# Dealing the tiles of each table from six runs of a sorted list, with both experts' blocks fetched on change

**Profile.** How to read it: one execution, slowest core, us unless ns; L and a number is a source line. 1 busy time by engine, 2 the same in 40 slices (tenths; PEclk the granted TensorE clock), 3 DMA queues, 4 the chain that set the end, 5 groups by cost and what they waited for, 6 DMA issues and landing times.

```text
span 776.0 us, 27287 instructions
## 1 busy us (share of the span) xinstructions
PE 654.3 (84%) x9263; PEld 610.5 (79%) x9263; DVE 572.6 (74%) x1774; ACT 523.1 (67%) x1078; POOL 392.9 (51%) x494
## 2 busy tenths in 40 slices
PE   1858343599999979999988966889999999999994
PEld 1644133488999978999878866879999999999994
DVE  5688951499866697789788945657777777778874
ACT  3863562277656666667777645658888888888883
POOL 3177770125656423477754434445454554554752
PEclk9967556699999999999999989999999999999998
DMA  9993386945887986999998599899989999899860
GB/s 271 265 241 144 135 231 203 303 120 160 273 261 230 246 254 173 303 276 295 326 385 297 184 262 321 331 368 332 333 312 380 309 398 354 284 382 405 321 190 0
DMA packets 133025, 210.67 MB, mean 271 GB/s; under 512 B 28940, under 2 KB 92061, under 8 KB 132816
## 3 DMA queue, kind: packets, MB, share of 16 engines
q1 hardware_dynamic: 114832, 189.00, 74.0%
q0 software_dynamic: 16000, 20.61, 10.0%
q10 hardware_dynamic: 2112, 0.03, 0.2%
HBM read 206.52 MB, written 32.75 MB: 308 GB/s over the span
## 4 chain that ended last, share of the span: by engine, by line
PE 40%; SPq 6%; DVE 6%; DMA 4%; issue 4%; ACT 1%; POOL 0%; POOLq 0%; DVEq 0%; ACTq 0%
PE bank L1152 6%; PE bank L1151 6%; PE bank L1153 6%; PE bank L1168 6%; PE bank L1167 5%; PE bank L1166 5%; DMA stage<-w_blocks 3%; SPq L353 2%; SPq L534 2%; DVE split_w L1638 1%; PE bank L1162 1%; PE bank L1068 1%; SPq L492 1%; PE bank L989 1%; SPq L489 1%
## 5 line engine op out<-in xcount | busy, mean ns | idle before, releaser
L841 ACT ACTIVATE pay<-bank 128x512 f32<-128x512 f32 x312 | 187.3, 600 | 143.5 <-PE bank L1153 142.1
L667 POOL DMA_INDIRECT out<-pay x156 | 169.8, 1089 | 223.9 <-DVE pay L1649 105.3
L1638 DVE SCALAR_TENSOR_TENSOR split_w<-pay,split_w 128x512 f16<-128x512 f32 x312 | 214.2, 692 | 69.4 <-ACT split_w L846 61.8
L846 ACT ACTIVATE split_w<-pay 128x512 f16<-128x512 f32 x312 | 194.5, 624 | 0.0
L628 POOL DMA_INDIRECT pay_rows<-pay,slot x128 | 131.7, 1029 | 45.9 <-issue 36.3
L1151 PE MATMUL bank<-pay,stage 128*128 128x128 f16 x728 | 135.5, 221 | 11.6 <-DMA stage<-w_blocks 11.0
L1152 PE MATMUL bank<-pay,stage 128*128 128x128 f16 x728 | 135.8, 223 | 0.0
L1153 PE MATMUL bank<-pay,stage 128*128 128x128 f16 x728 | 135.0, 220 | 0.0
L1167 PE MATMUL bank<-stage,split_w 128*128 128x128 f16 x728 | 134.0, 222 | 0.0
L1168 PE MATMUL bank<-stage,split_w 128*128 128x128 f16 x728 | 134.0, 222 | 0.0
L1166 PE MATMUL bank<-stage,split_w 128*128 128x128 f16 x728 | 133.9, 221 | 0.0
(11 more groups left out here) (231 smaller groups left out, 1658.3 us busy)
## 6 DMA issues: line engine op xcount, KB each, us to landing
stage<-w_blocks SPq DMA_DIRECT2D x182, 544.0 KB
split_w<-w_blocks SPq DMA_DIRECT2D x130, 544.0 KB
pay<-pay_rows SPq DMA_DIRECT2D x158, 66.5 KB
w_blocks<-split_w SPq DMA_DIRECT2D x8, 512.0 KB
pay<-in_x SPq DMA_DIRECT2D x2, 1280.0 KB, 9.5
out<-pay POOLq DMA_INDIRECT x156
stage<-in_L_ffn_W SPq DMA_DIRECT2D x1, 2048.0 KB
stage<-in_L_ffn_W SPq DMA_DIRECT2D x4, 512.0 KB, 10.7
```

Source lines behind the costliest of these rows:

```text
L667: nc.gpsimd.indirect_dma_start(out=out_rows, out_offset=bass.IndirectOffsetOnAxis(ap=prow[s][:, TOKEN:TOKEN + 1].bitcast(I32), axis=0), in ...
L841: nc.scalar.activation(hid[v % 4], hid_bank[v % 3][:, :], ACT.Gelu, scale=1.0 / S4096).then_inc(gelu_ready, 1)
L846: nc.scalar.activation(hh[v % 4], hid[v % 4], ACT.Copy, scale=S64).then_inc(high_ready, 1)
L1638: V.scalar_tensor_tensor(out=hl[v % 4], in0=hid[v % 4], scalar=S64, in1=hh[v % 4], op0=ALU.mult, op1=ALU.subtract).then_inc(split_ready, 1)
```

**Old kernel.**

| | before |
|---|---|
| time, median of 3 runs | 783.06 us (782.53 to 783.4) |
| profiled execution | 778.18 us, span 776.0 us |
| TensorE (PE) busy | 654.3 us (84%) |
| VectorE (DVE) busy | 572.6 us (74%) |
| ScalarE (ACT) busy | 523.1 us (67%) |
| GpSimd (POOL) busy | 392.9 us (51%) |
| HBM read, written | 206.52 MB, 32.75 MB |
| weight block transfers issued or skipped | 312, 544.0 KB each |

**Computes.**

```python
def graph(x, adj, W1, b1, W2, b2, fusion_w):        # x: (128, 128, 128), five node groups of 25, 9, 7, 6, 6
    for g, idx in enumerate(GROUPS):
        h = graph_conv(x[:, idx], adj[:, idx][:, :, idx], W1[g], b1[g])
        out_g = graph_conv(h, adj[:, idx][:, :, idx], W2[g], b2[g])
        fused = fused.at[:, idx, :].add(softmax(fusion_w)[g] * out_g)

def ffn(x, Wr, br, ln_g, ln_b, W1, b1, W2, b2):     # 16384 tokens, D 128, 8 experts, H 512, top 2
    top_p, top_idx = top_k(softmax(x @ Wr + br), 2)
    xe = layernorm(x) * ln_g[e] + ln_b[e]
    y[e] = gelu(xe @ W1[e] + b1[e]) @ W2[e] + b2[e]
    return sum of the two chosen y, weighted by top_p / sum(top_p)

x = x + graph(layernorm(x), adj, ...)
x = x + ffn(layernorm(x), ...)
```

**Patch.** The tables hold 24, 24, 24 and 84 tiles instead of 28, 24, 20 and 84, and the chunks' sizes follow. In a table, slot k takes the k-th sixth of the sorted list: step 6i + k gets list entry k * (n / 6) + i. A step has a fifth entry, and each of the two blocks is fetched only if it differs from the one in its buffer. The first weights of tiles 1 and 2 and the load of chunk 4 move into the tile loop, behind the rows of tiles 2 to 4. The normalised graph input is written contiguously over the rows of chunk 4 (which are loaded later), and its token numbers are written at tile 1.

```diff
-CH = 24
-CHUNKS = [(25, 16), (41, 20), (61, 20), (81, 24), (105, 23), (15, 10), (0, 15)]
-WIDTH = [16, 24, 24, 24, 24, 16, 16]
+CH = 28
+CHUNKS = [(25, 16), (41, 18), (59, 17), (76, 24), (100, 28), (15, 10), (0, 15)]
+WIDTH = [18, 18, 18, 24, 28, 18, 18]
...
-XG_PARTS = sum(len(r) for r in GROUPS) + 1
-STAGES = [(2, 0, 28), (3, 28, 52), (4, 52, PHASE), (NC - 1, PHASE, TILES + AHEAD)]
+XG_PARTS = sum(len(r) for r in GROUPS)
+STAGES = [(2, 0, 24), (3, 24, 48), (4, 48, PHASE), (NC - 1, PHASE, TILES + AHEAD)]
...
-NODES_AT = {7 + k: range(81 + 2 * k, 83 + 2 * k) for k in range(12)}
-NODES_AT.update({29 + k: range(105 + 3 * k, min(108 + 3 * k, 128)) for k in range(8)})
-NODES_AT.update({37 + k: range(15 + 2 * k, 17 + 2 * k) for k in range(3)})
-NODES_AT.update({40 + k: range(21 + k, 22 + k) for k in range(4)})
-NODES_AT.update({END + 10 + k: range(k, k + 1) for k in range(15)})
+NODES_AT = {7 + k: range(76 + 2 * k, 78 + 2 * k) for k in range(12)}
+NODES_AT.update({29 + k: range(100 + 3 * k, min(103 + 3 * k, 128)) for k in range(10)})
+NODES_AT.update({39 + k: range(15 + 2 * k, 17 + 2 * k) for k in range(5)})
+NODES_AT.update({END + 10 + k: range(3 * k // 2, min(3 * (k + 1) // 2, 15)) for k in range(10)})
...
-        def xn(a, b):
-            if b <= low_nodes:
-                return pay[:, CHUNKS[EARLYC][0] + a:CHUNKS[EARLYC][0] + b, 0:D]
-            return gpost[:, 0, a - low_nodes:b - low_nodes, :]
+        last_rows = slice(CHUNKS[EARLYC][0], sum(CHUNKS[EARLYC]))
+        xn = pay[:, last_rows, :].rearrange("p n r -> p (n r)")[:, 0:NG * D]
...
             def write_x(g):
                 to = 0
                 for first, count in GROUPS[g]:
-                    for a, b in ((first, min(first + count, low_nodes)), (max(first, low_nodes), first + count)):
-                        if a < b:
-                            sp.dma_start(xg_dram[g][:, to * D:(to + b - a) * D].rearrange("b (i d) -> b i d", d=D),
-                                         xn(a, b)).then_inc(xg_out, 16)
-                            to += b - a
+                    sp.dma_start(xg_dram[g][:, to * D:(to + count) * D], xn[:, first * D:(first + count) * D]).then_inc(xg_out, 16)
+                    to += count
...
-            def load_weights(a, b, changed, k):
-                sp.dma_start(wbuf[2 * k], w_dram[bass.ds(a, 128), :], cond=changed).then_inc(in_wa[k], 16)
-                sp.dma_start(wbuf[2 * k + 1], w_dram[bass.ds(b, 128), :]).then_inc(in_wb[k], 16)
+            def load_weights(a, b, new_a, new_b, k):
+                sp.dma_start(wbuf[2 * k], w_dram[bass.ds(a, 128), :], cond=new_a).then_inc(in_wa[k], 16)
+                sp.dma_start(wbuf[2 * k + 1], w_dram[bass.ds(b, 128), :], cond=new_b).then_inc(in_wb[k], 16)
...
             for t in range(AHEAD):
                 load_row(load_step(t)[0], t, None)
-            for t in range(1, SLOTS // 2):
-                first_weights(t)
-            load_chunk(4)
             for t in range(PHASE):
...
-                place, a, b, changed = load_step(t + AHEAD)
+                place, a, b, new_a, new_b = load_step(t + AHEAD)
                 load_row(place, (t + AHEAD) % RING, (t + AHEAD) // RING if t + AHEAD >= RING else None)
+                if t + 1 < SLOTS // 2:
+                    first_weights(t + 1)
+                if t == SLOTS // 2 - 1:
+                    load_chunk(4)
                 if t >= SLOTS // 2:
...
-                (tline[:, :], [[1, TABLE]], 0, 0), (vrow[:, 2, :], [[REGION, PAIRS]], -2 * DUMMY, 0),
+                (tline[:, 0:FEW], [[1, FEW // SLOTS], [FEW // SLOTS, SLOTS]], 0, 0),
+                (tline[:, FEW:FEW + MANY], [[1, MANY // SLOTS], [MANY // SLOTS, SLOTS]], 0, 0),
+                (tline[:, FEW + MANY:FEW + MANY + AHEAD], [[1, AHEAD]], MANY, 0), (vrow[:, 2, :], [[REGION, PAIRS]], -2 * DUMMY, 0),
...
             for t in range(PHASE):
+                if t == 1:
+                    pool.wait_ge(xg_out, 16 * XG_PARTS)
+                    nc.gpsimd.iota(tokens[:, last_rows], pattern=[[1, CHUNKS[EARLYC][1]], [0, 1]], base=last_rows.start,
+                                   channel_multiplier=N)
...
-                V.tensor_tensor(steps[:, t0 + fresh + AHEAD:e1 + AHEAD, 3], tfirst[:, t0 + fresh:e1],
-                                tfirst[:, t0 + fresh - SLOTS:e1 - SLOTS], ALU.not_equal).then_inc(table_ready, 1)
+                for k in range(2):
...
+                    last = V.tensor_tensor(steps[:, t0 + fresh + AHEAD:e1 + AHEAD, 3 + k], tfirst[:, k, t0 + fresh:e1],
+                                           tfirst[:, k, t0 + fresh - SLOTS:e1 - SLOTS], ALU.not_equal)
+                last.then_inc(table_ready, 1)
```

More of the change, by code:

```diff
@@ L93 @@
 SLOTS = 6
+FEW, MANY = STAGES[0][2], TILES - PHASE
 BLOCK = 4 * H + D
@@ L138, in build @@
         gpost = sb("gpost", [128, 2, 4, D])
-        stat = sb("stat", [128, NG, 6])
+        stat = sb("stat", [128, CH, 6])
         ln = sb("ln", [128, 2, 6, CH])
@@ L169, in build @@
         tri = sb("tri", [PAIRS, PAIRS])
-        tline = sb("tline", [PAIRS, TABLE])
-        inpair = sb("inpair", [PAIRS, TABLE])
+        tline = sb("tline", [PAIRS, STAGES[0][2] + TABLE - PHASE])
+        inpair = sb("inpair", [PAIRS, TABLE - PHASE])
         ahead = scratch[0:PAIRS, 0:TABLE]
@@ L175, in build @@
         tint = sb("tint", [PAIRS, 2], I32)
[L176 to L179, removed]
+        tfirst = sb("tfirst", [1, 2, TABLE])
+        trest = scratch[0:1, TABLE:2 * TABLE]
+        steps = sb("steps", [1, TABLE, 5], I32)
+        padrow = sb("padrow", [1, 1, PAIRS])
         padint = sb("padint", [1, PAIRS], I32)
@@ L197, in build @@
         pick64 = bd[:, :, :, :].rearrange("p a k n -> p (a k n)")[0:E, 0:E * D]
-        low_nodes = CHUNKS[EARLYC][1]
         adjs = zs[:, :, :].rearrange("p a n -> p (a n)")[:, 0:NG * NG]
@@ L204, in build @@
         assert OFF2[5] + 2 * D + 1 <= 4 * 4 * max(ROWS)
-        def xn(a, b):
-            if b <= low_nodes:
-                return pay[:, CHUNKS[EARLYC][0] + a:CHUNKS[EARLYC][0] + b, 0:D]
-            return gpost[:, 0, a - low_nodes:b - low_nodes, :]
+        last_rows = slice(CHUNKS[EARLYC][0], sum(CHUNKS[EARLYC]))
+        xn = pay[:, last_rows, :].rearrange("p n r -> p (n r)")[:, 0:NG * D]
+        tokens = pay[:, :, TOKEN:TOKEN + 1].bitcast(I32)
         lng = sb("lng", [128, E])
@@ L489, in load_row @@
                 sp.dma_start(prow[s], pay_dram[bass.ds(r, 128), :]).then_inc(in_tile[s], 16)
-            def load_weights(a, b, changed, k):
-                sp.dma_start(wbuf[2 * k], w_dram[bass.ds(a, 128), :], cond=changed).then_inc(in_wa[k], 16)
-                sp.dma_start(wbuf[2 * k + 1], w_dram[bass.ds(b, 128), :]).then_inc(in_wb[k], 16)
+            def load_weights(a, b, new_a, new_b, k):
+                sp.dma_start(wbuf[2 * k], w_dram[bass.ds(a, 128), :], cond=new_a).then_inc(in_wa[k], 16)
+                sp.dma_start(wbuf[2 * k + 1], w_dram[bass.ds(b, 128), :], cond=new_b).then_inc(in_wb[k], 16)
             def load_step(r):
-                place, a, b, changed = load_values(steps[0:1, bass.ds(r, 1), :].rearrange("p t k -> p (t k)"),
+                place, a, b, new_a, new_b = load_values(steps[0:1, bass.ds(r, 1), :].rearrange("p t k -> p (t k)"),
                                                    mybir.EngineType.SP, DUMMY * 128)
@@ L500, in load_step @@
                         nc.s_assert_within(b, 0, (E - 1) * 128, skip_runtime_bounds_check_because=why),
-                        nc.s_assert_within(changed, 0, 1, skip_runtime_bounds_check_because=why))
+                        nc.s_assert_within(new_a, 0, 1, skip_runtime_bounds_check_because=why),
+                        nc.s_assert_within(new_b, 0, 1, skip_runtime_bounds_check_because=why))
             def first_weights(t):
-                _, a, b, changed = load_step(t + AHEAD)
-                load_weights(a, b, changed, t)
+                _, a, b, new_a, new_b = load_step(t + AHEAD)
+                load_weights(a, b, new_a, new_b, t)
             sp.wait_ge(w_out, 16 * (E + 2))
@@ L546, in _ @@
                         sp.wait_ge(e_ready, 2 * t - 5)
-                    load_weights(a, b, changed, t % SLOTS)
+                    load_weights(a, b, new_a, new_b, t % SLOTS)
             with sp.Fori(PHASE // RING, TILES // RING) as i:
                 for s in range(RING):
-                    place, a, b, changed = load_step(i * RING + (s + AHEAD))
+                    place, a, b, new_a, new_b = load_step(i * RING + (s + AHEAD))
                     load_row(place, (s + AHEAD) % RING, i + (s + AHEAD) // RING)
                     sp.wait_ge(e_ready, i * UNITS + (2 * s - 5))
-                    load_weights(a, b, changed, s % SLOTS)
+                    load_weights(a, b, new_a, new_b, s % SLOTS)
             for s in range(RING):
@@ L593, in _ @@
                                         base=SIZE[g] - 1, pattern=[[SIZE[g], BATCHES[g]]], channel_multiplier=-1)
```

(39 more changed lines are left out.)

**Outcome.** The edit saved 1.7% of the run time.

| | before | after |
|---|---|---|
| time, median | 782.79 us (782.17 to 783.4, 4 runs) | 768.88 us (768.36 to 770.16, 4 runs) |
| profiled execution | 778.18 us, span 776.0 us | 768.71 us, span 767.0 us |
| bytes moved | 210.67 MB | 128.78 MB |
| TensorE busy | 654.3 us | 655.4 us |

The ratio is 0.9825, with a 95% interval of 0.9808 to 0.9842: the kernel is 13.9 us faster by the medians.

A forecast was written before the change was run, and what follows sets the result against it. The prediction took two stretches as limited by transfers rather than TensorE, with TensorE fully busy after 550 us. It summed 10 + 3 - 2 + 19 - 3 = 27 us, so 783 - 27 = 756 us, range 744 to 770 us.

The forecast's parts named there:

- Early order: At the loop's start, rows of tiles 2 to 4 ahead of chunk 4's load save TensorE one early wait, about 10 us.
- Smaller gate and long packets: Before the tiles start, five fewer scattered nodes and graph input leaving in long packets gain an estimated 3 us more.
- Weights of tile 3 behind the larger chunk: At the loop's start, tile 3's weights now follow the larger chunk 4, taking 2 us off the gain.
- Half the weight bytes: In TensorE's later idle 26 us, halved block traffic returns 14.5 us of weight waits, plus 4.5 us of the rest: 19 us.
- the last chunk's nodes, scattered sooner: In TensorE's later idle time, earlier scatters account partly for 4.5 us of the expected 19 us.
- One more register read: On SyncE's queue, one more read per tile, a new cost listed with chunk 4's later ranking, 3 us in the sum.
- Later ranking of chunk 4: Chunk 4's ranking ends two tiles later than before, just where TensorE wants it, an estimated 3 us of cost.

**Why the prediction was right, and where it was wrong.**

The forecast was 756 us, 27 us of gain, from early waits and from fewer weight bytes. The measured gain was 13.9 us, 768.88 us, half of that. It lies inside the range of 744 to 770 us, but only just, and that is owed to the width of the range: the larger term of the sum failed. "By the ratios" below means the difference of two ratios to the kernel before, times 783 us.

**The main cause of the outcome is the earlier start of the tile loop, not the dealt tables or the fetches on change.** With the tables sorted again, the second expert's block always fetched and the step back at four entries, while the chunk sizes, the order of the node scatters, the early order and the contiguous input stayed changed, the kernel took 761.23 us, a ratio of 0.9758 to before (0.9707 to 0.9809), against 0.9825 (0.9808 to 0.9842) of the whole change. In its trace tile 4 began 19.9 us earlier than before, and the last tile 18.2 us. So the rest of the change gains about 19 us (2.42% of 783 us), and dealing and fetching on change, with the fifth entry that they need, cost about 5 us of it (0.67%). The two intervals just touch: that the dealt tables cost something is likely and not certain, that they gained nothing near the expected 19 us is shown.

- **Early order: 10 us expected.** The rows of tiles 2 to 4 were put ahead of chunk 4's load. TensorE's wait for its transposed input at tile 2 went from 8.6 to 0.7 us, and putting the old order back made the kernel 7.4 us slower (a ratio of 0.9919 against 0.9825). Right, a little smaller.
- **Smaller gate and long packets: 3 us expected.** The gate is what must be scattered before the tiles start. Tile 0 began 5.8 us earlier in the trace, and up to 10.2 us earlier in traces of kernels that do the same up to there, against one trace of before. The sign was right and the size low; smaller chunks and longer packets weren't told apart.
- **Weights of tile 3 behind the larger chunk: 2 us of cost expected,** 2.6 us measured as TensorE's wait.
- **Half the weight bytes: 19 us of gain expected. This is the step that failed.** The prediction took TensorE's waits for weight blocks, with the DMA engines at 0.79 to 1.04 of their time, as waits for bandwidth. More than half of the weight blocks went (115 fetched instead of 262), all bytes fell from 210.67 to 128.78 MB, and from tile 58 to tile 70 the kernel took 56.7 us instead of 56.1 us. What paces those tiles is in large part SyncE's queue. From tile 58 on it also issues 28 stores of empty rows that pad the experts' regions, three per tile, after a wait for the last table. With these stores, their register reads and that wait moved to ScalarE's queue, the tiles took 43.1 us and the kernel 754.85 us, with the same weight bytes. The Trainium skill, in "DMA: Bandwidth & Descriptors", section "Anatomy of one DMA — SWDGE (gpsimd) path", says that the transfer engines don't wait on semaphores and that any such wait is on the issuing sequencer. The trace agrees for SyncE's queue too: its wait for the last table, 8.5 us, held back rows and weights that needed nothing of that table. And with four entries in a step, 190.67 MB on the queue (761.23 us) and 145.55 MB (761.41 us) took the same time.
- **A small part of these 19 us did come:** the prediction named the last chunk's nodes, scattered sooner, as one source. Before, SyncE waited 9.1 us at tile 70 for these scatters; the wait is gone, and tiles 70 to 72 took 7.8 us instead of 11.3 us.
- **One more register read: counted among 3 us of costs.** This term was too small. The read of a step went from a median of 0.30 us to 1.07 us with the fifth entry. Between two kernels that both fetch the second block always, five entries against four made 781.84 us out of 761.23 us, 2.3% by the ratios. In the changed kernel, where fewer bytes move, the same read cost less: one flag for both blocks and four entries took 761.41 us, 0.84% or 6.6 us by the ratios, although 38 MB more moved. So late issue and large transfers add up, where each alone costs little or nothing; that the three tiles of prefetch hide one of them and not both is a possible reason, and only argued. With five entries, fewer bytes did gain about 13 us by the ratios (0.9991 against 0.9825), but only what the slower read had made them cost.
- **Later ranking of chunk 4: an estimated 3 us of cost.** No wait of that kind shows; tiles 24 to 28 took 27.6 us, less than the 29.1 us before.
- **Missed: a node scatter costs GpSimd as much inside the loop as ahead of it.** The five nodes taken out of the gate went into tiles 29 to 43, two and three per tile, at about 1.27 us each, and GpSimd fell behind. TensorE waited 8.7 us at tile 46, and tiles 44 to 48 took 26.1 us instead of 18.3 us. With the ten nodes of chunk 5 spread over ten tiles instead of five, these tiles took 16.8 us and the kernel 756.13 us, 11.1 us less by the ratios. The forecast counted the gain of moving five nodes and not the place where they went.

What stays open: whether the read is slow because of five entries or because a step of 20 bytes begins at changing alignments wasn't tried. Nor is it settled what holds tiles 58 to 70 at 57.6 us with four entries and fewer bytes. SyncE's loads of rows stand 4.9 us apart there, against 5.2 us in the changed kernel. The padding stores are part of it, since moving them helps, but they were moved together with the wait for the last table, and how the gain divides between the two wasn't measured.

**What to carry to other kernels.**

A wait whose releaser is a transfer says only that the data came late: before bandwidth is blamed, compare when the queue issued the transfer with when it could have, and read what stands ahead of it in that queue. Count the time per tile of every engine and every issuing queue, not only the compute engines; when work moves out of a start-up phase, check that the tiles that receive it have room for it. And an added table entry, cheap on paper, has to be priced on the queue that reads it.

**What the runs showed of the hardware.**

- A read of five 32-bit entries into SyncE's registers took a median of 1.07 us (0.52 to 1.11 us in the hardware loop), a read of four 0.30 us (0.295 to 0.33 us). All kernels of a width agree on these medians within a few ns. The Trainium skill, in "DMA: Bandwidth & Descriptors", section "Latency and other measured facts", gives a floor of about 600 ns for a `tensor_load`; here the short read lies at half of that, so the measurement decides.
- A skipped conditional fetch still holds the issuing queue: its issue instruction is recorded with 0.07 to 0.11 us, against 0.33 us for most that are carried out, and the instructions around it remain.
- A node's indirect scatter of 128 rows takes GpSimd 0.96 us and 0.30 us until the next begins. In the stretch from 375 to 410 us the DMA share was 1.02 before and 0.51 after, and the median of six such scatters was 0.96 us in both.
